# A GNN and 64 routed experts on one core: the crowded experts' products in split operands, and one activation path

## The chip, the core and the metric

The kernel runs on one core of a Trainium2 chip. The metric is the device time of one execution in microseconds (us). Before the change it is 1236.04 us, the median of 3 runs (1235.22 to 1237.42). In the text PE is the matrix engine (TensorE), PEld its weight loads, DVE the vector engine, ACT the scalar (activation) engine, POOL GpSimd, and SP the engine that issues most DMAs.

## The reference, cut to what matters

Shapes: `x` and `adj` are (32, 256, 256) fp32. There are 64 experts, with W1 (64, 256, 1024) and W2 (64, 1024, 256).

```python
x = x + gnn(layernorm(x), adj)          # three layers adj @ (x @ W) + b, relu on two
# then, on the layer norm of that, with T = 8192 tokens:
scores = x @ W_hash.T
buckets = jnp.mod(jnp.floor(scores * 8.0 + 0.0).astype(jnp.int32) + 0, 64)
flat_e = buckets[:, :2].reshape(-1)     # two experts for a token
C = 320                                 # rows an expert takes; what is over is dropped
h = jax.nn.gelu(jnp.einsum('ecd,edf->ecf', buf, W1) + b1[:, None, :], approximate=False)
y = jnp.einsum('ecf,efd->ecd', h, W2) + b2[:, None, :]
x = x + (mean of a token's two results, 0 for a dropped one)
```

## The kernel before

**First stage, the GNN (to about 420 us).** Sixteen pairs of graphs go through the three layers. Some of its products are already made as split products (`split_product`, L960): each operand is a high part of type `fp32r` and a remainder of the same type, and hi x hi + hi x lo + lo x hi are accumulated, three matmuls for one fp32 matmul. The others (`product`, L949) are plain fp32 matmuls. DVE also finds each token's two experts and its place in them, and POOL writes the rows to a list per expert in HBM (`rows_hbm`).

**Second stage, the experts (from about 420 us to the end).** Every engine runs a loop (`Fori`) of 16 rounds, with 4 places `u` in a round. Place u of round j is expert j + FIRST[u], that is 32+j, j, 16+j, 48+j. An expert has a class, read from a word in SBUF at the start of a round: narrow (at most 128 rows) or wide (more, worked as CAP = 320 rows). For each engine the code of both classes is there, and a branch picks one (`by_class`). For expert number i (0 to 63, in the order of execution) the steps are:

- `rows_in` on PE (L1058): transposes of the expert's rows, into two PSUM banks. `rows_out` on DVE (L907) copies them to `xt`.
- `up` on PE (L1074): for each of 8 blocks f of the hidden layer two fp32 matmuls (k = 0, 1), w1 stationary, the rows moving (128 or 320 columns), into one of 4 PSUM banks (`H_BANKS`). Block f waits until the gelu of block f-4 has emptied its bank.
- `gelus` on ACT (L614): 8 activations with the bias, one for a block, PSUM to `h` in SBUF, of 128 or 320 columns.
- `down` on PE (L1090): h stationary, w2 moving (256 columns): 8 fp32 matmuls for a narrow expert, 24 for a wide one (row blocks of 128, 128 and 64).
- `biases` on ACT (L626) make weight x bias. `results_out` on DVE (L923) makes weight x y + that. POOL (L497) adds the rows to the output in HBM by indirect DMA, one for each row block.

PE's order in a step i is up(i+1), rows_in(i+2), down(i). DVE's is rows_out(i+2), results_out(i). ACT's is gelus(i+1), biases(i). SP loads w1, w2, rows and bias for the expert four places on, each when its buffer comes free (`load_w1` after up, `load_w2` after down, `load_rows` after the results), and writes filler rows behind each expert's list (`fill`).

## Time and profile before

| | |
|---|---|
| median of 3 runs | 1236.04 us |
| profiled execution, its own time | 1234.25 us |
| its span in the trace | 1232.5 us |
| PE busy | 1115.5 us (91%) |
| ACT busy | 618.0 us (50%) |
| DVE busy | 424.3 us (34%) |
| POOL busy | 370.9 us (30%) |
| experts that are wide / narrow | 22 / 42 |

The span is what the trace covers, and the execution's own time is 1.75 us longer. The number of wide experts is read from the page: it lists 22 row loads of 260 KB (two blocks) and 42 of 130 KB. Busy time says how much an engine worked, not what it waited for. The chain of waits (section 4 of the page) says which engine's work ended each wait on the way to the end.

### The profile page before, as it was taken

What the parts mean: (1) busy time and instruction counts of PE and PEld (TensorE: products, weight loads), DVE (VectorE), ACT (ScalarE), POOL (GpSimd) and SP (SyncE); (2) the same over time, 40 slices, a digit from 0 to 9 for tenths busy, and PEclk for the clock granted to TensorE, in tenths of its full rate; (3) what the DMA queues carried; (4) which work ended last, traced back from release to release, by engine and by line L of the source; (5) the groups of instructions that cost most, each with busy time, mean ns of one, the idle gap of its engine ahead of it and who ended that gap; (6) DMA issues with size and microseconds to landing.
All of it is one profiled execution on the core that took longest, in us unless ns stands there. A gap on an engine that the chain in (4) does not pass through costs nothing.

```text
span 1232.5 us, 23643 instructions
## 1 busy us (share of the span) xinstructions
PE 1115.5 (91%) x6129; PEld 926.8 (75%) x6130; DVE 424.3 (34%) x1431; ACT 618.0 (50%) x1136; POOL 370.9 (30%) x424
## 2 busy tenths in 40 slices
PE   6699999999995299999999999999999999999995
PEld 5588888788785177877878778788777777777773
DVE  2488988989987301111101111111111111111010
ACT  3255555565553145546556556455445445455451
POOL 2145555555554302212112221211112221121121
PEclk9799999999998599999999999999999999999997
DMA  9423423223111148769869878868656666767631
GB/s 323 161 87 110 134 84 108 84 62 112 59 56 40 49 160 267 239 207 281 251 206 276 253 204 269 255 212 269 183 179 204 210 198 187 212 206 201 182 68 15
DMA packets 156789, 211.45 MB, mean 172 GB/s; under 512 B 11800, under 2 KB 137429, under 8 KB 155744
## 3 DMA queue, kind: packets, MB, share of 16 engines
q1 hardware_dynamic: 136800, 191.27, 47.6%
q0 software_dynamic: 19968, 19.94, 9.0%
q8 instruction: 9, 0.15, 0.0%
q14 instruction: 12, 0.10, 0.0%
HBM read 181.99 MB, written 47.26 MB: 186 GB/s over the span
## 4 chain that ended last, share of the span: by engine, by line
PE 80%; DVE 9%; issue 3%; SPq 2%; ACT 2%; POOL 1%; DMA 1%; POOLq 0%; ACTq 0%; DVEq 0%
PE ps L1090 31%; PE ps L1074 29%; PE ps L949 9%; PE ps L960 8%; PE ps L1058 2%; DVE rows L747 2%; DVE prod L754 2%; DVE adj_lo L686 1%; ACT h L614 1%; SPq L273 1%; DVE stats L656 1%; PE ps L986 1%; DVE s_lo L686 1%; ACT y_hi L517 1%; DMA x_in<-in_x_dram 1%
## 5 line engine op out<-in xcount | busy, mean ns | idle before, releaser
L1090 PE MATMUL ps<-w_sb,h 128*128 128x256 f32 (+1 forms) x1728 | 390.9, 382 | 2.8 <-issue 1.8
L1074 PE MATMUL ps<-xt,w_sb 128*128 128x128 f32 (+1 forms) x2048 | 365.2, 334 | 21.4 <-ACT h L614 20.8
L1074 PEld LDWEIGHTS ps<-xt,w_sb 128*128 128x128 f32 x2048 | 293.4, 192 | 92.3 <-ACT h L614 28.8
L1090 PEld LDWEIGHTS ps<-w_sb,h 128*128 128x128 f32 (+1 forms) x1728 | 302.7, 179 | 72.7 <-issue 8.4
L497 POOL DMA_INDIRECT out_dram<-y_out,row_i x104 | 159.2, 1531 | 646.1 <-DVE y_out L923 489.9
L614 ACT ACTIVATE h<-ps,eb_t 128x128 f32<-128x128 f32 (+1 forms) x512 | 198.4, 422 | 92.6 <-PE ps L1074 76.9
L614 ACT ACT_TABLE_LOAD x64 | 82.1, 1283 | 291.0 <-PE ps L1074 285.6
L420 POOL DMA_INDIRECT expert_rows<-payload,slot x128 | 136.0, 1062 | 101.6 <-DVE payload L826 37.3
L923 DVE SCALAR_TENSOR_TENSOR y_out<-ps,xr,y_bias 128x256 f32<-128x256 f32 x108 | 48.0, 478 | 339.3 <-PE ps L1090 339.3
L907 DVE COPY xt<-ps 128x256 f32<-128x256 f32 x64 | 36.0, 562 | 363.5 <-PE ps L1058 363.5
L949 PE MATMUL ps<-gw_sb,h_t 128*128 128x256 f32 x512 | 115.7, 379 | 0.0
L949 PEld LDWEIGHTS ps<-gw_sb,h_t 128*128 128x128 f32 x512 | 94.8, 190 | 11.6
L522 ACT ACTIVATE h_t<-ps,gb_sb 128x256 f32<-128x256 f32 x128 | 53.8, 472 | 64.2 <-PE ps L960 64.2
L626 ACT ACT_TABLE_LOAD x64 | 82.1, 1283 | 4.6 <-issue 3.7
L517 ACT CAST s_hi<-ps 128x512 fp32r<-128x512 f32 x64 | 37.5, 587 | 51.6 <-PE ps L949 51.6
L949 PE MATMUL ps<-adj_t,xn 128*128 128x256 f32 x256 | 61.6, 396 | 0.5
L960 PE MATMUL ps<-adj_hi,s_hi 128*128 128x256 f32 x128 | 38.3, 299 | 22.3 <-DVE s_lo L686 22.1
L428 POOL TENSOR_TENSOR rstd<-var_e,minus_half 128x4 f32<-128x4 f32 x32 | 33.3, 1040 | 83.5 <-DVE var_e L669 83.5
L949 PEld LDWEIGHTS ps<-adj_t,xn 128*128 128x128 f32 x256 | 49.1, 197 | 9.7 <-issue 3.1
L1058 PE MATMUL ps<-ident,xr 128*128 128x128 f32 x216 | 36.0, 273 | 17.4 <-DMA xr<-expert_rows 17.4
L626 ACT ACTIVATE y_bias<-eb_bc,xr 128x256 f32<-128x256 f32 x108 | 50.0, 502 | 1.0 <-DVE y_out L923 0.2
L686 DVE TENSOR_TENSOR s_lo<-ps,s_hi 128x512 fp32r<-128x512 f32 x64 | 43.9, 688 | 12.0 <-ACT s_hi L517 9.6
(112 smaller groups left out, 1104.9 us busy)
## 6 DMA issues: line engine op xcount, KB each, us to landing
w_sb<-in_L_ffn_W_dram SPq DMA_DIRECT2D x128, 1024.0 KB, 6.0
expert_rows<-spare_rows SPq DMA_DIRECT2D x64, 130.0 KB, 4.6
x_in<-in_x_dram SPq DMA_DIRECT2D x16, 512.0 KB, 6.3
adj_in<-in_adj_dram SPq DMA_DIRECT2D x16, 512.0 KB, 5.3
eb_bc<-in_L_ffn_b_dram SPq DMA_DIRECT2D x64, 128.0 KB, 5.4
out_dram<-x SPq DMA_DIRECT2D x16, 512.0 KB, 3.5
xr<-expert_rows SPq DMA_DIRECT2D x22, 260.0 KB
xr<-expert_rows SPq DMA_DIRECT2D x42, 130.0 KB
```

What stands on the lines that cost most here:

```text
L420: nc.gpsimd.indirect_dma_start(out=rows_hbm, out_offset=bass.IndirectOffsetOnAxis(ap=slot[:, c:c + 1], axis=0), in_=payload[:, k, t, :], i ...
L497: nc.gpsimd.indirect_dma_start(out=out, out_offset=bass.IndirectOffsetOnAxis(ap=row_i[0:m, u, c:c + 1], axis=0), in_=y_out[0:m, u, c, :], ...
L517: nc.scalar.copy(to, frm).then_inc(done, 1)
L522: last = nc.scalar.activation(to[:, g, hb, :], bank(b, g)[:, hb, :], ACT.Relu, bias=bias[:, hb:hb + 1])
L614: nc.scalar.activation(h[:, u % 2, f, 0:w], ps[:, H_BANK + f % H_BANKS, 0:w], ACT.Gelu, bias=eb1_t[:, f, bias]).then_inc(S["gelu_done"], 1)
L626: last = nc.scalar.activation(y_bias[0:m, at, :], eb2_bc[0:m, u, :], ACT.Copy, scale=xr[0:m, u, at, WEIGHT:WEIGHT + 1])
L686: nc.vector.tensor_tensor(lo[:, g, :, :], frm, hi[:, g, :, :].bitcast(fp32), ALU.subtract).then_inc(S[made_now], 1)
L949: last = nc.tensor.matmul(to[:, b, :], lhs(k, b), rhs(k), start=(k == 0), stop=(k == KD - 1))
L960: last = nc.tensor.matmul(to[:, b, :], lhs(l, k, b), rhs(m, k), start=(k == 0 and at == 0), stop=(k == KD - 1 and at == 2))
L1058: last = nc.tensor.transpose(XT_BANKS[:, k, at * P:at * P + m], xr[0:m, u, at, half(k)], ident[0:m, 0:m])
L1074: last = nc.tensor.matmul(ps[:, H_BANK + f % H_BANKS, 0:w], w1_sb[:, u, k, half(f)], xt[:, u % 2, k, 0:w], start=(k == 0), stop=(k == KD - 1))
L1090: last = nc.tensor.matmul(y_bank(at, m), h[:, u % 2, f, at * P:at * P + m], w2_sb[:, u, f, :], start=(f == 0), stop=(f == JF - 1))
```

## The change

For wide experts, both products become split products as in the GNN. `up` makes three one-pass matmuls from `w1_hi, w1_lo` and `xt_hi, xt_lo`, and `down` from `h_hi, h_lo` and `w2_hi, w2_lo`. The parts are made anew for every wide expert: w1 (both parts), the transposed rows and h on DVE, the high part of w2 on ACT and its low part on DVE. The low parts of w1 and w2 are written over the weights themselves. Narrow experts keep fp32 matmuls. The gelu is outside the branch now: all experts take activations of 320 columns, and one wait covers two blocks. Waits that both classes have stand ahead of the branch. SP and POOL know two classes, with the filler grown from 128 to 192 rows. The last round of ACT stands behind its loop.

```diff
-    FILL = P
+    FILL = P + P // 2
...
+            def w2_high(j, u, c):
...
+                def wide():
+                    if not (is_first(j) and u < 2):
+                        act.wait_ge(S["down_done"], i)
+                    act.wait_ge(w2_loaded[u], 16 * (j + 1))
+                    for part in range(2):
+                        fs = slice(part * JF // 2, (part + 1) * JF // 2)
+                        nc.scalar.copy(w2_hi[:, u % 2, fs, :], w2_sb[:, u, fs, :]).then_inc(S["w2_hi"], 1)
+                narrow_or_wide(act, c, narrow, wide)
-            def gelus(j, u, c):
+            def gelus(j, u):
...
+                for f in range(JF):
+                    if f % 2 == 0:
+                        act.wait_ge(S["hid_ps"], JF * i + f + 2)
+                    nc.scalar.activation(h[:, u % 2, f, :], ps[:, H_BANK + f % H_BANKS, 0:CAP], ACT.Gelu,
+                                         bias=eb1_t[:, f, bias]).then_inc(S["gelu_done"], 1)
...
+            def hidden_parts(j, u, c):
...
+                def wide():
+                    for part in range(2):
+                        fs = slice(part * JF // 2, (part + 1) * JF // 2)
+                        dve.wait_ge(S["w2_hi"], 2 * i + part + 1)
+                        nc.vector.tensor_tensor(w2_lo[:, u, fs, :], w2_sb[:, u, fs, :],
+                                                w2_hi[:, u % 2, fs, :].bitcast(fp32),
+                                                ALU.subtract).then_inc(S["w2_lo"], 1)
...
+                    for part in range(2):
...
+                        dve.wait_ge(S["gelu_done"], JF * i + (part + 1) * JF // 2)
+                        nc.vector.tensor_copy(h_hi[:, u % 2, fs, :], h[:, u % 2, fs, :]).then_inc(S["h_parts"], 1)
+                        dve.wait_ge(S["h_parts"], 4 * i + 2 * part + 1)
+                        nc.vector.tensor_tensor(h_lo[:, u % 2, fs, :], h[:, u % 2, fs, :],
+                                                h_hi[:, u % 2, fs, :].bitcast(fp32),
+                                                ALU.subtract).then_inc(S["h_parts"], 1)
...
             def rows_out(j, u, c):
...
+                def wide():
+                    up_done()
+                    dve.wait_ge(w1_loaded[u], 16 * (j + 1))
+                    for part in range(2):
+                        cols = slice(part * F // 2, (part + 1) * F // 2)
+                        nc.vector.tensor_copy(w1_hi[:, u % 2, :, cols],
+                                              w1_sb[:, u, :, cols]).then_inc(S["w1_parts"], 1)
...
+                        nc.vector.tensor_tensor(w1_lo[:, u, :, cols], w1_sb[:, u, :, cols],
+                                                w1_hi[:, u % 2, :, cols].bitcast(fp32),
+                                                ALU.subtract).then_inc(S["w1_parts"], 1)
+                    dve.wait_ge(S["xt_ps"], i + 1)
+                    nc.vector.tensor_copy(xt_hi[:, u % 2, :, :], XT_BANKS[:, :, 0:CAP]).then_inc(S["xt_parts"], 1)
...
                 for u in range(U):
+                    hidden_parts(*later(j, u, 1), c[u + 1])
                     rows_out(*later(j, u, 2), c[u + 2])
                     results_out(j, u, c[u])
...
             def up(j, u, c):
...
+                def wide():
+                    pe.wait_ge(S["xt_parts"], 2 * i + 2)
+                    for f in range(JF):
+                        if f % (JF // 2) == 0:
+                            pe.wait_ge(S["w1_parts"], 4 * i + 2 * f // (JF // 2) + 2)
+                        bank_free(f)
+                        for k in range(KD):
+                            for at, (wp, xp) in enumerate(((w1_hi[:, u % 2], xt_hi), (w1_hi[:, u % 2], xt_lo),
+                                                           (w1_lo[:, u], xt_hi))):
+                                last = nc.tensor.matmul(ps[:, H_BANK + f % H_BANKS, 0:CAP], wp[:, k, half(f)],
+                                                        xp[:, u % 2, k, :], start=(k == 0 and at == 0),
+                                                        stop=(k == KD - 1 and at == 2))
+                        last.then_inc(S["hid_ps"], 1)
...
             def down(j, u, c):
...
+                    for at, m in blocks(CAP):
+                        for f in range(JF):
+                            if at == 0 and f % (JF // 2) == 0:
+                                pe.wait_ge(S["w2_lo"], 2 * i + f // (JF // 2) + 1)
+                                pe.wait_ge(S["h_parts"], 4 * i + 2 * f // (JF // 2) + 2)
+                            for n, (hp, wp) in enumerate(((h_hi, w2_hi[:, u % 2]), (h_hi, w2_lo[:, u]),
+                                                          (h_lo, w2_hi[:, u % 2]))):
```

On ACT, the gelu of the first place in a round. Before, in the narrow branch (L612 to L614; REGISTER_ALU and ISA rows are waits and what reckons their values):

```order
L612 REGISTER_ALU
L613 ISA [waits down_done]
L614 REGISTER_ALU [waits hid_ps]
L614 ACT_TABLE_LOAD
L614 ACTIVATE h<-ps,eb_t 128x128
L613 REGISTER_ALU
L614 ISA [waits hid_ps]
L614 ACTIVATE h<-ps,eb_t 128x128
```

The same place now (L633 is `w2_high`, taken by wide experts, L645 the gelu of all):

```order
L630 ISA [waits down_done]
L633 CAST w_hi<-w_sb 128x1024 [waits w2_loaded1]
L633 CAST w_hi<-w_sb 128x1024
L235 UNCONDITIONAL_BRANCH
L641 REGISTER_ALU
L644 ISA [waits down_done]
L645 REGISTER_ALU [waits hid_ps]
L645 ACTIVATE h<-ps,eb_t 128x320
L645 ISA
L645 ACTIVATE h<-ps,eb_t 128x320
```

The two casts stand ahead of a wide expert's gelus, the table load is no longer in the loop, and the activations have 320 columns.

On DVE, the start of the first step of a round. Before, the copy of a narrow expert's rows (L907) is the first work there:

```order
L214 REGISTER_ALU x2
L214 COMPARE_AND_BRANCH
L905 ISA
L906 REGISTER_ALU [waits hid_ps]
L907 COPY xt<-ps 128x2x128 [waits xt_ps]
```

Now the parts of h of the expert that PE's `up` is at (L957 and L960, where that expert is wide) stand before that copy (L976):

```order
L959 ISA
L960 TENSOR_TENSOR h_lo<-h,h_hi 128x1280 [waits h_parts]
L956 REGISTER_ALU
L957 CAST h_hi<-h 128x1280 [waits gelu_done]
L959 REGISTER_ALU
L960 TENSOR_TENSOR h_lo<-h,h_hi 128x1280 [waits h_parts]
L228 UNCONDITIONAL_BRANCH
L225 REGISTER_ALU x2
L225 COMPARE_AND_BRANCH
L971 ISA
L975 REGISTER_ALU [waits hid_ps]
L976 COPY xt<-ps 128x256 [waits xt_ps]
```

The copy is queued behind the waits for the gelus (`gelu_done`) of the expert before it.

On PE, the start of a wide expert's `up` at the first place of a round. Before:

```order
L1068 REGISTER_ALU [waits w1_loaded1]
L1072 ISA [waits xt_sb]
L1074 MATMUL ps<-xt,w_sb 128x320 [waits gelu_done]
L1074 MATMUL ps<-xt,w_sb 128x320
L1072 REGISTER_ALU
L1074 MATMUL ps<-xt,w_sb 128x320 [waits gelu_done]
L1074 MATMUL ps<-xt,w_sb 128x320
L1072 REGISTER_ALU
L1074 MATMUL ps<-xt,w_sb 128x320 [waits gelu_done]
```

And now, one hidden block of it:

```order
L1177 ISA [waits xt_parts]
L1161 ISA [waits w1_parts]
L1182 MATMUL ps<-xt_hi,w_hi 128x320 [waits gelu_done]
L1182 MATMUL ps<-xt_lo,w_hi 128x320
L1182 MATMUL ps<-xt_hi,w_lo 128x320
L1182 MATMUL ps<-xt_hi,w_hi 128x320
L1182 MATMUL ps<-xt_lo,w_hi 128x320
L1182 MATMUL ps<-xt_hi,w_lo 128x320
L1161 REGISTER_ALU
```

Six one-pass matmuls stand in the place of two fp32 ones, behind waits for DVE's parts instead of for the load.

## Rows read from the trace of the kernel before

**Rows 1.** The page: span and busy time of the engines, and the chain's shares.

```profile
span 1232.5 us, 23643 instructions
PE 1115.5 (91%) x6129; PEld 926.8 (75%) x6130; DVE 424.3 (34%) x1431; ACT 618.0 (50%) x1136; POOL 370.9 (30%) x424
...
PE 80%; DVE 9%; issue 3%; SPq 2%; ACT 2%; POOL 1%; DMA 1%; POOLq 0%; ACTq 0%; DVEq 0%
```

**Rows 2.** Chain of waits in order of time: start us, us, engine and line.

```profile
525.12 8.61 PE ps L1074 x32
542.18 10.77 PE ps L1090 x48
570.00 8.61 PE ps L1074 x32
...
867.22 8.81 PE ps L1074 x32
884.74 10.70 PE ps L1090 x48
895.44 8.81 PE ps L1074 x32
```

**Rows 3.** Waits, whole trace: us in total, times, longest us.

```profile
PE ps L1074 <- ACT h L614: 20.8, 42, 0.7
```

**Rows 4.** Timeline, a narrow `up`: start us, us, engine, line, tiles.

```profile
716.72 1.95 PE L1074 MATMUL ps<-xt,w_sb 128*128 128x128 f32 x16
717.45 1.28 ACT L614 ACT_TABLE_LOAD   x1 [1.75 <-PE ps L1074]
718.74 2.97 ACT L614 ACTIVATE h<-ps,eb_t 128x128 f32<-128x128 f32 x8
719.16 2.05 PE L1074 MATMUL ps<-xt,w_sb 128*128 128x128 f32 x16 [0.49 <-ACT h L614]
721.05 0.38 PE L1058 MATMUL ps<-ident,xr 128*128 128x128 f32 x2
```

**Rows 5.** Groups by line and shape, 440 to 1232 us: busy us, mean ns of one.

```profile
L614 ACT ACTIVATE h<-ps,eb_t 128x320 f32<-128x320 f32 x172 | 86.4, 527 | 59.4 <-PE ps L1074 59.2
L907 DVE COPY xt<-ps 128x256 f32<-128x256 f32 x41 | 17.4, 425 | 250.6 <-PE ps L1058 250.6
L907 DVE COPY xt<-ps 128x640 f32<-128x640 f32 x21 | 17.3, 825 | 96.3 <-PE ps L1058 96.3
```

**Rows 6.** Timeline, three wide gelus back to back.

```profile
898.21 1.36 ACT L614 ACTIVATE h<-ps,eb_t 128x320 f32<-128x320 f32 x3
```

**Rows 7.** Timeline of PE in the GNN, split product of 256 columns.

```profile
303.44 0.28 PE L960 MATMUL ps<-y_hi,gw_lo 128*128 128x256 f32 x1
...
304.39 0.29 PE L960 MATMUL ps<-y_lo,gw_hi 128*128 128x256 f32 x1
```

**Rows 8.** Groups by line and shape, 60 to 400 us: elementwise work in the GNN.

```profile
L686 DVE TENSOR_TENSOR s_lo<-ps,s_hi 128x512 fp32r<-128x512 f32 x60 | 41.3, 688 | 9.2 <-ACT s_hi L517 6.7 <-issue 2.4
L704 DVE TENSOR_TENSOR xb<-x_in,gb_bc 128x1024 f32<-128x1024 f32 x14 | 17.1, 1225 | 3.3 <-DVE x L722 3.3
L551 ACT COPY payload<-rows 128x1024 f32<-128x1024 f32 x16 | 16.8, 1050 | 11.2 <-DMA expert_rows<-payload,slot 11.2
```

**Rows 9.** Windows: us, busy us of each engine, PEclk, DMA share, GB/s.

```profile
482.00:840.00 358.00, 344.68 (x1886) 283.95 (x1885) 42.77 (x112) 198.99 (x368) 73.51 (x48) 1.00 0.80 243
867.00:1177.00 310.00, 304.36 (x1493) 238.37 (x1492) 35.53 (x88) 149.40 (x264) 61.17 (x40) 1.00 0.66 195
...
549.00:552.00 3.00, 3.00 (x15) 1.78 (x14) 0.00 (x0) 0.00 (x0) 0.00 (x0) 1.00 0.00 0
...
558.00:561.00 3.00, 3.00 (x16) 2.64 (x15) 0.30 (x2) 1.78 (x2) 1.98 (x2) 1.00 1.10 310
```

**Rows 10.** Timeline, one of POOL's sends of results.

```profile
869.61 1.55 POOL L497 DMA_INDIRECT out_dram<-y_out,row_i  x1 [15.14 <-issue]
```

**Rows 11.** The page's DMA queues: packets, MB, share of 16 engines.

```profile
q8 instruction: 9, 0.15, 0.0%
```

More of the change, by code:

```diff
@@ L150, in gnn_then_hash_routed_experts @@
             prod = sb1("prod", [P, K * TPP, D])
+        xt = sb("xt", [P, 2, KD, P])
+        xt_hi = sb("xt_hi", [P, 2, KD, CAP], fp32r)
+        xt_lo = sb("xt_lo", [P, 2, KD, CAP], fp32r)
         h = sb("h", [P, 2, JF, CAP])
-        xt = sb("xt", [P, 2, KD, CAP])
+        w1_hi = sb("w1_hi", [P, 2, KD, F], fp32r)
+        w2_hi = sb("w2_hi", [P, 2, JF, D], fp32r)
+        h_hi = sb("h_hi", [P, 2, JF, CAP], fp32r)
+        h_lo = sb("h_lo", [P, 2, JF, CAP], fp32r)
         eb1_in = w1_sb[0:E, U - 1, 0, :]
@@ L1069, in body @@
                     for f in range(JF):
-                        if not (is_first(j) and u == 0 and f < H_BANKS):
-                            pe.wait_ge(S["gelu_done"], JF * i + f + 1 - H_BANKS)
+                        bank_free(f)
                         for k in range(KD):
-                            last = nc.tensor.matmul(ps[:, H_BANK + f % H_BANKS, 0:w], w1_sb[:, u, k, half(f)],
-                                                    xt[:, u % 2, k, 0:w], start=(k == 0), stop=(k == KD - 1))
+                            last = nc.tensor.matmul(ps[:, H_BANK + f % H_BANKS, 0:P], w1_sb[:, u, k, half(f)],
+                                                    xt[:, u % 2, k, :], start=(k == 0), stop=(k == KD - 1))
@@ L1079, in down, with narrow @@
+                by_class(pe, c, narrow, wide)
             def down(j, u, c):
                 i = U * j + u
-                def body(w):
+                def narrow():
                     pe.wait_ge(w2_loaded[u], 16 * (j + 1))
                     pe.wait_ge(S["y_made"], i + 1)
-                    for at, m in blocks(w):
-                        for f in range(JF):
-                            if at == 0:
-                                pe.wait_ge(S["gelu_done"], JF * i + f + 1)
-                            last = nc.tensor.matmul(y_bank(at, m), h[:, u % 2, f, at * P:at * P + m],
-                                                    w2_sb[:, u, f, :], start=(f == 0), stop=(f == JF - 1))
+                    for f in range(JF):
+                        pe.wait_ge(S["gelu_done"], JF * i + f + 1)
+                        last = nc.tensor.matmul(y_bank(0, P), h[:, u % 2, f, 0:P], w2_sb[:, u, f, :],
+                                                start=(f == 0), stop=(f == JF - 1))
+                    last.then_inc(S["down_done"], 1)
@@ new lines, in wide @@
+                def wide():
+                    pe.wait_ge(S["y_made"], i + 1)
+                    for at, m in blocks(CAP):
+                        for f in range(JF):
+                            if at == 0 and f % (JF // 2) == 0:
[3 more added lines that the diff above has]
+                                                          (h_lo, w2_hi[:, u % 2]))):
+                                last = nc.tensor.matmul(y_bank(at, m), hp[:, u % 2, f, at * P:at * P + m],
+                                                        wp[:, f, :], start=(f == 0 and n == 0),
+                                                        stop=(f == JF - 1 and n == 2))
@@ L1092, in body @@
                     last.then_inc(S["down_done"], 1)
-                by_class(pe, c, body)
+                narrow_or_wide(pe, c, narrow, wide)
             c0 = classes_in(mybir.EngineType.PE, 0)
```

130 lines of the change are left out of this document (81 added, 49 removed).

## The prediction, made before the changed kernel ran

> **What bounds the kernel now.** I read the page first: PE is busy 91% of the span and 80% of the chain that ended last is PE; DVE, ACT and POOL work a third to a half of the time [rows 1]. Then the chain in order of time. In the second stage it is one PE stretch after another, and only two patterns occur: a round of 44.88 us (525.12 to 570.00) with one wide expert and three narrow ones, and pairs of 28.22 us (867.22 to 895.44) of a wide and a narrow one [rows 2]. So a narrow expert takes (44.88 - 28.22) / 2 = 8.33 us and a wide one 28.22 - 8.33 = 19.89 us. 42 x 8.33 + 22 x 19.89 = 787 us, which is the second stage. In a wide expert the products are 8.61 us of `up` and 10.77 us of `down` [rows 2]. Then the waits: the one regular hole in PE is 20.8 us in 42 waits of `up` for a gelu [rows 3]. The timeline shows its cause: the narrow `up` starts at 716.72, ACT gets its first block 0.73 us later, loads an activation table for 1.28 us, and only then makes the gelu that frees the bank PE wants; PE stands 0.49 us [rows 4]. Last the DMA share by window, since the change shortens the time that the loads have: 0.80 over the first nine rounds, with stretches at 1.10 and at 0.00 inside one round [rows 9].
>
> **Wide products.** A 320-column fp32 matmul takes 8.61 / 16 = 538 ns, four streams of 134.5 ns. A 256-column one takes 10.77 / 24 = 449 ns, four of 112 ns [rows 2]. The one-pass split products of the GNN start every (304.39 - 303.44) / 8 = 119 ns at 256 columns [rows 7], so three cost 357 ns against 449, not three quarters of it.
> - `down`: 72 x 119 ns = 8.57 us for 10.77, gain 2.20 us. Floor 72 x 112 = 8.06 (gain 2.7).
> - `up`: 48 matmuls of 320 columns, of which there is no row. Floor 134.5 ns each (6.46 us, gain 2.15). Ceiling: the 7 ns that the row at 256 adds to its stream, taken twice for the waits between blocks, 148 ns (7.10 us, gain 1.5). I take 140 ns: 6.7 us, gain 1.9.
> A wide expert gains 4.1 us (3.7 to 4.85) on PE, if nothing is late.
>
> **The gelus.** The order shows no table load in ACT's loop any more, since no branch holds the gelu alone. In a narrow `up` the pair wait costs one block: a block is two matmuls, 0.50 us (1.95 / 4 in rows 4), so the first gelu starts at 0.73 + 0.50 = 1.23 us and, at 527 ns [rows 5], ends at 1.76. PE wants that bank at 4 x 0.50 = 1.99. Later gelus come every (1.36 - 0.53) / 2 = 0.42 us [rows 6], faster than PE's 0.50. The hole closes: 42 x 0.49 = 20.6 us. In a wide `up` ACT first makes two casts of 1024 elements, 1.05 us each by its copy [rows 8]: they run from the end of the last `down`, 0.1 to 2.2 us, the first gelu ends at 2.8, and PE wants its bank at 4 x 0.84 = 3.4. Nothing stalls. The wider gelus (0.53 for 0.37 us) lie in ACT's idle time: 8 of them, 4 us, in a step of 7.8.
>
> **What is late next: DVE, once for each wide expert.** It gets, for a wide one, six subtractions of two SBUF operands with 1024 elements or more, four casts and two PSUM reads of 640. A subtraction of 1024 costs 1.225 us [rows 8]; the slope from 512 to 1024, (1225 - 688) / 512 = 1.05 ns an element, gives 1.49 for 1280. For a cast from SBUF there is no row: 1.225 and 1.49 from above (one element a cycle, as everything DVE does here), half that slope, 0.7 and 0.85, from below. Sum: 6 subtractions 4 x 1.225 + 2 x 1.49 = 7.9, casts 3.1 to 5.4, PSUM 2 x 0.825 [rows 5]: 12.6 to 15.0 us. The neighbours of a wide expert are narrow ones, so it has 24 us. It is the order that makes it late. With t = 0 at the start of the wide `up`, a block each 0.84 us:
> - gelus 0 to 3 end at 4.6 (block 3 at 3.6, then two gelus); h_hi, h_lo of the first half to 7.1 (fast cast) or 7.7; the last gelu at 7.95; second half to 10.4 or 10.9; behind it the copy of the next, narrow expert's rows, 0.43 [rows 5], to 10.9 or 11.4.
> - PE: `up` to 6.7, transposes 0.4, `down` of the narrow expert 8 x 0.449 = 3.6, to 10.75. Then it wants that copy.
> PE waits 0.2 to 0.8 us: I take 0.5. The w1 parts and split rows of a wide expert are made a step earlier (5.0 + 1.65 us from about 0.8, its transposes being there at about 5), done by 7.7, before PE's 8.6. The low half of w2 is ready at 3.7, long before.
>
> **The sum**, against the profiled execution, 1234.25 us (span 1232.5 + 1.75; the median is 1.8 us above it): 22 x (4.1 - 0.5) = 79.2, narrow 20.6, together 99.8 us. 1234.25 - 99.8 = 1134.5, and with the median's 1.8: **1136 us**. Row loads (two blocks of 260 KB become three for the few experts between 128 and 256 rows), a filler half as large again and the copied last ACT round I cost at nothing: DMA that PE doesn't wait for.
>
> **A rule of the skill on ports.** POOL's sends take 1.55 us each [rows 10] and fall just where DVE begins the parts. The Trainium skill, in "SBUF — State Buffer", section "Who interferes with whom", says that a DVE instruction in a two-port mode, or one with two SBUF inputs against a GpSimd instruction that reads SBUF, waits until the other has finished. By it nearly all of DVE's new work could be held. No run here shows that: DVE's one two-input row [rows 8] has the slope of the others. The same notes, in "VectorE: DVE Perf Modes", section "Mode 2×_2P — use both read ports for one tensor", give an fp32 copy within SBUF two elements a cycle; by it my casts are the fast ones and the stall is 0.2 us, 6 us less in all.
>
> **Rivals.**
> 1. *DVE gets held by POOL's sends.* A wide expert's three sends are 4.7 us and a narrow one's 1.55; if one or two land on the chain from the gelus to the copy, PE waits 2 to 3.5 us for a wide expert instead of 0.5: 33 to 66 us given back, 1169 to 1202. For: every send starts just after the results, when the new work starts. Against: the first half of that work (w2's low part) has 1 us to spare and the last gelus come 6 us later, when a narrow expert's send is over.
> 2. *The loads bound the first nine rounds.* A round's DMA work is 0.80 x 44.9 = 36 us [rows 9], 37 with the larger filler, and the forecast's round is 44.9 - 3.6 - 1.5 = 39.8 us: 0.93 of the engines. The narrow stretches are at 1.10 already and the wide `down` at 0.00, so a backlog forms in one and drains in the other. If 1 to 3 us of a round leak out: 9 to 27 us, 1145 to 1163. Against: loads run four experts ahead, 31 us, and PE never waits for one after the first.
> 4. *The table loads stay*, so that the change doesn't do what it says for ACT. Then a narrow expert's first gelu ends at 1.23 + 1.28 + 0.53 = 3.04, PE stands 1.05 us, not 0.49: the 20.6 us gained become 24 lost, and wide ones lose some 0.6 us: 1136 + 44 + 14 = 1194.
> 5. *Slower.* The hi and lo chains come one after another before each product: DVE can't work ahead of PE, w1's parts (6.7 us) and h's parts (4 us) both stand on the path. Place: `rows_out` of a wide expert queued behind a late `results_out`. It decides from 5.0 us of exposed DVE work for a wide expert (4.1 + 20.6 / 22); with all 10.7 us exposed, 1236 - 111 + 235 = 1360. Against: DVE is busy 12% of the second stage now (42.77 of 358 us, rows 9), and each part has most of a step's head start.
>
> **How the numbers follow.** Forecast, 1120 to 1150: 0.64 (own range from gains of 3.7 to 4.85 and stalls of 0.2 to 0.8). Below it (floors reached, no stall: 22 x 4.85 + 21 = 127 us, down to 1109): 0.04. Rival 1: 0.11. Rival 2: 0.09. Rival 3: 0.04. Rival 4: 0.03. Rival 5: 0.05. The range runs from 1116, near the floors, to 1170, which takes in rival 2 and the light end of rivals 1 and 3; what is left out is about 0.17. A difference of 0.2% (2.5 us) is what a measurement here can tell. Faster: 0.94. Within it: 0.01, where part of rival 5 or a mixture of rivals would end. Slower: 0.05.
>
> **What would show it.** In the profile after: no ACT_TABLE_LOAD in the loop; no wait of the narrow `up` for gelus; wide products at 119 ns (`down`) and about 140 ns (`up`) from start to start; PE waiting for the copy of a narrow expert's rows after each wide `up` + narrow `down`, 22 times about 0.5 us; pairs of 24.2 us and rounds of 39.8. DVE's casts show which of my two prices holds. The forecast is wrong if PE waits for loads (rival 2), if DVE instructions last longer beside POOL's sends (rival 1), if the instruction queue moves some megabytes (rival 3), or if the wide matmuls start more than 150 ns apart.

## The result, and the profile after

The changed kernel takes **1160.47 us** (median of 4 runs, 1160.03 to 1162.66), the kernel before 1235.63 us in the same measurement (1234.86 to 1237.42). The ratio is 0.9399, with a 95% interval of 0.9388 to 0.9411. The forecast was 1136 with a range of 1116 to 1170: the direction held and so did the mechanism of the split products, but 25 of the 100 us that it promised are missing. The time lies outside 1120 to 1150, which the forecast had from its own terms. It lies inside the stated range, which had been widened for the rivals; as none of those came in this kernel, that part is luck. In the profiled executions the span falls from 1232.5 to 1158.0 us.

The page after, which answers to [rows 1] and [rows 11]:

```profile
span 1158.0 us, 25592 instructions
PE 1039.9 (90%) x7009; PEld 956.3 (83%) x7010; DVE 677.2 (58%) x1673; ACT 528.4 (46%) x1053; POOL 406.4 (35%) x428
...
q8 instruction: 10, 0.16, 0.1%
q14 instruction: 12, 0.10, 0.0%
...
PE 69%; DVE 11%; issue 6%; ACT 4%; SPq 3%; DVEq 3%; DMA 1%; POOL 1%; ACTq 0%; POOLq 0%
```

PE's busy time has fallen by as much as the span, DVE's has risen by 253 us, and PE is still the chain. The chain of waits after, in order of time (start us, us, engine and line); it answers to [rows 2]:

```profile
522.39 7.03 PE ps L1182 x48
...
538.08 8.73 PE ps L1211 x72
...
563.41 7.03 PE ps L1182 x48
...
834.25 7.03 PE ps L1182 x48
...
850.41 8.69 PE ps L1211 x72
...
1082.29 7.04 PE ps L1182 x48
```

A round of one wide and three narrow experts is now 563.41 - 522.39 = 41.02 us (it was 44.88, and 39.8 forecast); a pair is (1082.29 - 834.25) / 10 = 24.80 us over ten pairs (28.22; 24.2 forecast). Half their difference is a narrow expert: 8.11 us, 0.22 less than before, where 0.49 was expected. A wide one is 24.80 - 8.11 = 16.69, 3.20 us less, where 3.6 was expected. 22 x 3.20 + 42 x 0.22 is 79.6 us; 74.5 is the difference of the spans, so 5 us were lost outside the pattern, in the first pass for what the trace shows (below).

Waits of PE and of its weight loads, whole trace (us in total, times, longest us), the ones that matter, against [rows 3]:

```profile
PEld ps L1150 <- issue: 17.4, 62, 0.5
...
PE ps L1211 <- issue: 6.4, 11, 2.5
PE ps L1150 <- issue: 5.9, 21, 0.3
PE ps L1169 <- DVE xt L976: 5.9, 21, 0.3
...
PE ps L1197 <- ACT h L645: 2.7, 10, 0.4
```

The 20.8 us of waits of `up` for gelus are gone. In their place the weight loads of the transposes (L1150) wait 62 times for nothing that the profile shows ("issue"). PE itself stands idle in 41 of these steps: 5.9 us ahead of the transposes, 2.7 ahead of a narrow `down` (L1197) and, without the longest wait, 3.9 ahead of a wide one (L1211), 12.5 us in all. The kernel before has such waits in its trace too, but fewer and shorter ones:

```profile
PEld ps L1058 <- issue: 3.8, 22, 0.3
```

```profile
PE ps L1090 <- issue: 1.8, 9, 0.2
```

The timeline of two narrow steps after, against [rows 4] (start us, us, engine, line, tiles, idle time before it and its releaser):

```profile
546.64 3.83 PE L1169 MATMUL ps<-xt,w_sb 128*128 128x128 f32 x32
...
547.84 3.71 ACT L645 ACTIVATE h<-ps,eb_t 128x320 f32<-128x320 f32 x8 [8.30 <-PE ps L1169]
550.48 0.43 PE L1150 MATMUL ps<-ident,xr 128*128 128x128 f32 x2
...
551.17 3.72 PE L1197 MATMUL ps<-w_sb,h 128*128 128x256 f32 x16 [0.26 <-ACT h L645]
...
558.84 0.92 PE L1150 MATMUL ps<-ident,xr 128*128 128x128 f32 x6 [0.29 <-issue]
```

The gelu starts 1.20 us after the product (1.23 was worked out), there is no table load, and the 32 matmuls run through in 3.83 us without the hole. But the next things on PE, the transposes or the `down` behind them, now start 0.26 to 0.29 us late. (The gelu named beside the 0.26 is one of the next expert, and `down` doesn't wait for it in the code; it only ended at that time.)

DVE's new work by line and shape (busy us, mean ns of one), against the prices from [rows 5] and [rows 8]:

```profile
L960 DVE TENSOR_TENSOR h_lo<-h,h_hi 128x1280 fp32r<-128x1280 f32 x44 | 65.7, 1493 | 1.5
L988 DVE TENSOR_TENSOR w_lo<-w_sb,w_hi 128x1024 fp32r<-128x1024 f32 x44 | 53.9, 1226 | 1.5
...
L957 DVE CAST h_hi<-h 128x1280 fp32r<-128x1280 f32 x44 | 36.9, 839 | 34.7 <-ACT h L645 34.5
L984 DVE CAST w_hi<-w_sb 128x1024 fp32r<-128x1024 f32 x44 | 30.4, 692 | 22.3 <-PE ps L1169 21.5 <-issue 0.8
```

### The profile page after: what moved, and what is told of

It is laid out like the page before. It is cut to its first block, busy times and chain, and to the rows that moved or that the text cites. A ratio compares the mean times of both kernels' runs of the same rounds, so it can differ in the third digit from the quotient of the medians.

```text
span 1158.0 us, 25592 instructions
## 1 busy us (share of the span) xinstructions
PE 1039.9 (90%) x7009; PEld 956.3 (83%) x7010; DVE 677.2 (58%) x1673; ACT 528.4 (46%) x1053; POOL 406.4 (35%) x428
## 4 chain that ended last, share of the span: by engine, by line
PE 69%; DVE 11%; issue 6%; ACT 4%; SPq 3%; DVEq 3%; DMA 1%; POOL 1%; ACTq 0%; POOLq 0%
PE ps L1211 17%; PE ps L1182 13%; PE ps L1169 11%; PE ps L1041 9%; PE ps L1052 8%; PE ps L1197 7%; ACT h L645 3%; DVEq L977 2%; PE ps L1150 2%; DVE rows L785 2%; DVE prod L792 2%; DVE h_hi L957 2%; DVE adj_lo L724 2%; SPq L281 1%; DVE stats L694 1%
## 5 line engine op out<-in xcount | busy, mean ns | idle before, releaser
L510 POOL DMA_INDIRECT out_dram<-y_out,row_i x108 | 195.3, 1809 | 534.8 <-DVE y_out L1013 336.1
L645 ACT ACTIVATE h<-ps,eb_t 128x320 f32<-128x320 f32 x512 | 237.2, 523 | 276.8 <-PE ps L1169 223.7
L1169 PEld LDWEIGHTS ps<-xt,w_sb 128*128 128x128 f32 x1344 | 158.4, 193 | 15.9 <-issue 14.7
L1169 PE MATMUL ps<-xt,w_sb 128*128 128x128 f32 x1344 | 164.1, 281 | 6.0 <-DVE xt L976 5.9
L1197 PE MATMUL ps<-w_sb,h 128*128 128x256 f32 x672 | 154.0, 382 | 2.7 <-ACT h L645 2.7
L1211 PE MATMUL ps<-w_hi,h_hi 128*128 128x256 f32 (+1 forms) x528 | 150.8, 286 | 4.8 <-issue 3.8
L1211 PE MATMUL ps<-w_lo,h_hi 128*128 128x256 f32 (+1 forms) x528 | 149.1, 282 | 2.5 <-issue 2.5
L1211 PE MATMUL ps<-w_hi,h_lo 128*128 128x256 f32 (+1 forms) x528 | 148.6, 281 | 0.0
L1197 PEld LDWEIGHTS ps<-w_sb,h 128*128 128x128 f32 x672 | 124.3, 190 | 20.9 <-ACT h L645 5.0
L1182 PE MATMUL ps<-xt_hi,w_hi 128*128 128x320 f32 x352 | 110.8, 315 | 1.4 <-ACT h L645 1.4
L1182 PE MATMUL ps<-xt_hi,w_lo 128*128 128x320 f32 x352 | 108.5, 308 | 0.0
L633 ACT CAST w_hi<-w_sb 128x1024 fp32r<-128x1024 f32 x44 | 43.9, 1046 | 119.8 <-PE ps L1211 84.6
L1211 PEld LDWEIGHTS ps<-w_hi,h_hi 128*128 128x128 f32 (+1 forms) x528 | 90.8, 172 | 8.2 <-issue 7.5
L1211 PEld LDWEIGHTS ps<-w_hi,h_lo 128*128 128x128 f32 (+1 forms) x528 | 90.8, 172 | 2.6 <-issue 2.6
L1211 PEld LDWEIGHTS ps<-w_lo,h_hi 128*128 128x128 f32 (+1 forms) x528 | 90.6, 172 | 0.0
```

The costliest lines, as they stand in the source:

```text
L510: nc.gpsimd.indirect_dma_start(out=out, out_offset=bass.IndirectOffsetOnAxis(ap=row_i[0:m, u, c:c + 1], axis=0), in_=y_out[0:m, u, c, :], ...
L633: nc.scalar.copy(w2_hi[:, u % 2, fs, :], w2_sb[:, u, fs, :]).then_inc(S["w2_hi"], 1)
L645: nc.scalar.activation(h[:, u % 2, f, :], ps[:, H_BANK + f % H_BANKS, 0:CAP], ACT.Gelu, bias=eb1_t[:, f, bias]).then_inc(S["gelu_done"], 1)
L1169: last = nc.tensor.matmul(ps[:, H_BANK + f % H_BANKS, 0:P], w1_sb[:, u, k, half(f)], xt[:, u % 2, k, :], start=(k == 0), stop=(k == KD - 1))
L1182: last = nc.tensor.matmul(ps[:, H_BANK + f % H_BANKS, 0:CAP], wp[:, k, half(f)], xp[:, u % 2, k, :], start=(k == 0 and at == 0), stop=(k = ...
L1197: last = nc.tensor.matmul(y_bank(0, P), h[:, u % 2, f, 0:P], w2_sb[:, u, f, :], start=(f == 0), stop=(f == JF - 1))
```

## The experiments

Theory A is the prediction's: what PE waits for is what it loses, so closing the 0.49 us hole gives 42 x 0.49 = 20.6 us. Theory B: between a narrow `up` and its `down` PE's instruction sequencer has to pass two branches, the waits and the transposes, and what it can't do ahead shows as idle time; the hole hid some of it. Each kernel was timed five times or more, beside the kernel before, and the ratios are to that. No row shows how far the sequencer is ahead; B is tested by the times that it gives.

The total of a kernel mixes the steady pattern with the first pass, which differs by some us from kernel to kernel. So it helps to have both parts for each run. A round is the mean of seven, a pair the mean of ten, in us from wide `down` to wide `down` in the chain of waits:

| kernel | round (1 wide, 3 narrow) | pair (1 wide, 1 narrow) |
|---|---|---|
| before | 44.87 | 28.22 |
| before, activation path alone | 44.43 | 28.04 |
| before, six waits more | 45.57 | 28.22 |
| changed | 41.01 | 24.80 |
| changed, old gelus | 49.7 (49.0 to 50.3) | 26.3 |
| changed, old gelus, one wait for two | 45.3 (44.9 to 46.4) | 27.2 |
| changed, two-way gelus | 40.14 | 24.48 |
| changed, transposes first | 40.7 | 24.35 |
| changed, six waits more | 41.8 | 24.82 |
| changed, both improvements | 41.0 (39.7 to 43.4) | 24.02 |
| the same, six waits more | 40.6 (39.7 to 41.1) | 24.03 |
| the same, fill ahead | 41.2 (39.5 to 44.0) | 24.04 |
| only `up` split | 42.76 | 26.46 |
| only `down` split | 42.65 | 26.40 |

**The activation path alone**, in the kernel before:

```
+ gelus(j, u): no branch; activation over 0:CAP; one wait for two blocks
+ biases: waits ahead of the branch, two-way branch; last round peeled
  (products, transposes, DVE, SP, POOL as before)
```

> The kernel before, with only ACT changed: gelus of 320 columns outside the branch, one wait for two blocks, no table load in the loop, last round behind the loop. PE's and DVE's code as before. Theory A (the prediction's): the 0.49 us hole of the 42 narrow experts was lost time, so it gives 20.6 us: 1215. Theory B: PE's sequencer, which must get through a branch and its waits between up, transposes and down, used the hole to run ahead, and without it the gaps stand open further on (0.29 us before the transposes, 0.38 more before down): a narrow expert gains 0.2 us at most, 8 us in all: 1227 or more, with no wait for gelus in up but idle time put down to issue ahead of the transposes and of down.

Measured 1229.24 us (1228.18 to 1229.61), ratio 0.9953 (0.9939 to 0.9967): 6 us, not 20. Its waits have no `up` waiting for a gelu after the first, and instead:

```profile
PEld ps L1063 <- issue: 17.3, 62, 0.5
```

```profile
PE ps L1095 <- ACT h L612: 7.9, 20, 0.5
...
PE ps L1063 <- issue: 5.8, 21, 0.3
```

These are the rows of the changed kernel again, without any split product: PE loses the hole's 20.8 us and gets 13.7 us of idle time in 41 steps, where it had 1.8 in 9. The prediction's term for the narrow experts is refuted at its own place.

**The changed kernel with the old gelus** (three-way branch, one wait for each gelu, 128 columns for a narrow expert):

```
- gelus: one path, 0:CAP, wait for two blocks
+ by_class(act, c, body(P), body(CAP)); wait_ge(hid_ps, JF*i + f + 1) for each f
```

> The changed kernel, with the gelus as before: by class, narrow ones of 128 columns, a wait for each block, a table load before the first. Theory A: the hole comes back at 0.49 us for each narrow expert (20.6 us), and a wide one, whose first gelu ends at 2.1 + 1.3 + 0.5 = 3.9 us and not at 2.6, stands some 0.3 to 0.5 us (7 to 11 us): 1188 to 1192. Theory B: narrow ones lose only 0.2 us each (8 us), wide ones the same 7 to 11: 1175 to 1180.

Measured 1255.53 us (1253.91 to 1256.83), ratio 1.0163 (1.0149 to 1.0177). Both theories missed by over 60 us, and the kernel is slower than before. The page shows something that no other run has, and the timeline a wide `up` beside it:

```profile
q14 instruction: 84, 0.69, 0.2%
```

```profile
537.63 1.28 ACT L633 ACT_TABLE_LOAD   x1 [5.30 <-issue]
538.92 1.99 ACT L633 CAST w_hi<-w_sb 128x1024 fp32r<-128x1024 f32 x2
541.99 1.28 ACT L645 ACT_TABLE_LOAD   x1 [1.08 <-issue]
...
543.87 0.63 PE L1183 MATMUL ps<-xt_hi,w_hi 128*128 128x320 f32 x1 [6.25 <-ACT h L645]
```

ACT's instructions are fetched again in the loop (0.69 MB where the others have 0.09 to 0.11), ACT stands idle 5.3 us for "issue", and two table loads enclose the casts. Which of the two costs how much needed a run of its own.

**The same with one wait for two gelus**, which takes ACT's round from 294 to 262 instructions in the program's order and leaves the table loads:

```
  by_class(act, c, body(P), body(CAP))
- wait_ge(hid_ps, JF*i + f + 1) for each f
+ if f % 2 == 0: wait_ge(hid_ps, JF*i + f + 2)
```

> The changed kernel with the gelus by class in the old three-way branch, so that each is again preceded by a table load and each narrow one has 128 columns, but with one wait for two gelus: ACT's round is 262 instructions, against 294 in the variant with one wait per gelu that took 1255.5 us and fetched its instructions anew in each round, 286 in the kernel before and 142 in the changed one. If the length of the round did it (instructions fetched anew beyond some length), this one stays short enough: 1155 to 1175, with the table loads costing no more than the old hole, and the instruction queue at its 0.1 MB. If the table loads did it: 1240 to 1256, with the instruction queue as small as it was.

Measured 1230.37 us (1229.26 to 1232.77), ratio 0.9965 (0.9954 to 0.9977). The instruction queue is back at 0.11 MB, and 25 us are gone. That is a net figure, since the run changes two things. The wide `up` waits for gelus 30.5 us in 23 waits instead of 70.2 (whole trace), which is where the fetch showed, and a round is 4.3 us shorter. The narrow `up` waits 38.3 us in 41 waits instead of 20.0, which is the price of one wait for two gelus when a table load stands before them; the pairs are 1 us longer, in part for it. So the repeated fetch cost more than 25 us; by the rounds, nine times 4.3, nearer 40. (The kernel before has 286 instructions in this round and 0.10 MB; how close it stood to the edge wasn't known.) The time lies between the two expected ranges, and the table loads cost far more than the old hole. The timeline of a wide `up`, and the granted clock in a window of it (us, busy us of PE, weight loads, DVE, ACT, POOL, clock, DMA share, GB/s):

```profile
576.45 1.28 ACT L633 ACT_TABLE_LOAD   x1 [1.88 <-PE ps L1199]
...
577.74 2.00 ACT L633 CAST w_hi<-w_sb 128x1024 fp32r<-128x1024 f32 x2
...
579.76 1.28 ACT L646 ACT_TABLE_LOAD   x1
581.05 1.78 ACT L646 ACTIVATE h<-ps,eb_t 128x320 f32<-128x320 f32 x4
...
581.63 0.42 PE L1184 MATMUL ps<-xt_hi,w_hi 128*128 128x320 f32 x1 [1.78 <-ACT h L646]
```

```profile
583.00:586.30 3.30, 3.30 (x15) 3.30 (x14) 2.19 (x2) 0.95 (x2) 0.00 (x0) 0.50 0.24 74
```

Table load, two casts, table load: 4.6 us of ACT stand before the first gelu of a wide `up`. PE waits 1.78 us, and 1.3 us after that wait its granted clock falls to 0.50, 1.2 GHz, for 3.3 us. This wide `up` takes 10.8 us (575.99 to 586.79) where the changed kernel needs 7.0. It is one of the dear ones: the chain of waits has the second half of `up` at 5.3 us in 6 of 22 and at 3.8 in the other 16, with the same wait of 1.78 us before the one at 536.74.

```profile
536.74 3.79 PE ps L1184 x24
...
581.63 5.33 PE ps L1184 x24
```

**Gelus by class in a two-way branch**, the changed kernel otherwise. Against the kernel just above this differs only in `narrow_or_wide` for `by_class`, two ways instead of three. Its trace has no table load in the loop:

```
+ narrow_or_wide(act, c, lambda: body(P), lambda: body(CAP))
      activation(h[..., 0:w], ps[..., 0:w])
```

> The changed kernel, with gelus of 128 columns for narrow experts (a branch with two ways, still without a table load, pair waits kept). Theory A: nothing waits for these gelus, so no change: 1160. Theory B: PE's last block of up is released by the gelu four blocks back; with gelus 0.37 us apart and not 0.45 it is released some 0.4 us earlier, the sequencer has more lead, and the gaps after up (0.29 and 0.38 us) shrink: 8 to 17 us less, 1143 to 1152.

Measured 1148.28 us (1146.13 to 1149.66), ratio 0.9297 (0.9284 to 0.9309). That is 12 us less than the changed kernel, as theory B said, and 82 us less than with the three-way branch. A round and a pair now give (40.14 - 24.48) / 2 = 7.83 us for a narrow expert, 0.50 less than before the change: as much as the hole of 0.49. PE's transposes wait less behind the shorter gelus, and PE's own 21 waits there (5.9 us) are gone:

```profile
PEld ps L1152 <- issue: 8.6, 42, 0.3
```

**Transposes first**, the changed kernel otherwise:

```
- up(*later(j, u, 1), c[u + 1]);  rows_in(*later(j, u, 2), c[u + 2])
+ rows_in(*later(j, u, 2), c[u + 2]);  up(*later(j, u, 1), c[u + 1])
  (DVE: rows_out ahead of hidden_parts in the same way)
```

> The changed kernel with another order: PE makes the transposes of expert i+2 before up(i+1) and not after it, DVE copies or splits those rows before it makes the parts of h. The wait of PE for DVE's copy after each wide up (0.26 us, 22 times, 6 us) should go. Theory B adds: the transposes' branch and waits now stand behind down, whose matmuls are slow enough for the sequencer to be ahead, so one of the two gaps after up goes too, 0.2 to 0.3 us for each of 64 experts (13 to 19 us): 1136 to 1142. Theory A: only the 6 us: 1154. Rival: the rows are wanted 4 us earlier, and with the DMA at 0.88 of its share PE waits for them: above 1160, with waits of the transposes for xr.

Measured 1149.76 us (1148.06 to 1150.42), ratio 0.9311 (0.9298 to 0.9324): 11 us less than the changed kernel, in the direction of B, but not its size. The trace says why it isn't more. The transposes want their rows earlier, and 7 waits for the load are there (`20.1` with the first one of 15.7, which all kernels have):

```profile
PE ps L1150 <- DMA xr<-expert_rows: 20.1, 7, 15.7
...
PE ps L1182 <- issue: 7.9, 14, 0.7
```

The changed kernel has 17.6 in 2, so the rows cost only 2.5 us more. The second row is the larger part: behind the transposes, which now stand ahead of `up`, PE is idle for "issue" before 14 of the wide `up`s. The gap has moved there. Of the 11 us some 3 lie in the first pass.

**Six satisfied waits** ahead of each narrow `down`, to price what the sequencer passes; once in the changed kernel, once in the kernel before:

```
+ for pad in range(6):
+     pe.wait_ge(S["hid_ps"], JF * i + pad + 1)     # all long reached
```

> The changed kernel with six more waits, all on counts long reached, ahead of each of the 42 narrow down products on PE, and nothing else. Theory A (the prediction's: only waits that are still open cost, and the hole was 0.49 us of waiting for a gelu): a wait that is already satisfied costs nothing, 1160 within 2 us. Theory B (without the hole PE's sequencer has no lead left, and each instruction that it passes between two products shows as idle time of PE): the six waits, with the register arithmetic of each, take some 0.2 to 0.5 us in full each of the 42 times, 1168 to 1182.

> The kernel before with the same six satisfied waits ahead of each narrow down product, and nothing else. Theory A: nothing, 1235 within 2 us. Theory B: the up product's stall for the gelus gives the sequencer no lead at its end either, but the two eights of its matmuls run behind the last bank wait, and the first gelu that down waits for comes late there, so that part of the same instructions is hidden: less than what the changed kernel pays, 1235 to 1245.

Measured: in the changed kernel 1164.71 us (1164.26 to 1167.49; ratio 0.9435, 0.9422 to 0.9448), 4.2 more; in the kernel before 1242.22 us (1241.14 to 1243.09; ratio 1.0057, 1.0044 to 1.0071), 6.6 more. Satisfied waits do cost, which theory A excludes. The totals seem to say that they cost less in the changed kernel, but 2.4 us is at the edge of what these intervals can tell, and the first pass is mixed in: with the pads it lacks the wait of 2.5 us for "issue" that the changed kernel has in it (below). The steady part is clearer. A round takes 45.57 us for 44.87 in the kernel before, and 41.8 for 41.0 in the changed one; the pairs don't change (28.22 and 28.22, 24.80 and 24.82). So six waits cost 0.70 us a round with the hole and 0.8 without it, and only where a narrow `down` follows a narrow `up`; behind a wide `up`, as in the pairs, they cost nothing. The hole hides at most 0.1 us of them. B in the form "the hole gives the sequencer its lead" has fallen.

**Both improvements together** (two-way gelus and transposes first):

> The changed kernel with both single improvements: gelus of 128 columns for narrow experts in a two-way branch (alone 1148.3), and the transposes ahead of the up product, with the copies out of them first on DVE (alone 1149.8). If the two close different gaps, their gains add: 1137 to 1140. If both close the same gap (the sequencer's lead in a narrow step), the second adds little: 1143 to 1149. Theory A has no gap left for either, and would say 1160.

Measured 1143.53 us (1139.86 to 1146.89), ratio 0.9253 (0.9235 to 0.9272). The two gains of 12 and 11 us add to 17, just inside the range expected for one and the same gap. But the pattern says otherwise: in the pairs the gains do add (0.32 and 0.45 us alone, 0.78 together), while in the rounds with three narrow experts nothing of them is left, 41.0 us as in the changed kernel. Where nothing waits for rows, the pairs show what the order is worth. From the chain of waits:

```profile
819.51 8.55 PE ps L1213 x72
...
828.28 7.01 PE ps L1184 x48
...
876.33 7.01 PE ps L1184 x48
```

Two pairs take 876.33 - 828.28 = 48.05 us, 24.0 each, just under the forecast's 24.2. But the rounds with three narrow experts now wait for rows:

```profile
707.77 3.95 DMA expert_rows<-spare_rows
712.04 6.96 DMA xr<-expert_rows
...
720.30 7.21 PE ps L1184 x48
```

**The same pads in this kernel**, where `down` follows `up` at once:

> The variant with both improvements (1143.5) with the six satisfied waits ahead of each narrow down product (the changed kernel took 4.2 us longer with them, the kernel before 6.6). If such instructions cost their time wherever they stand: 4 to 7 us more, 1147 to 1151. If PE's sequencer has a lead in this order of the work (the narrow down product follows the up product at once, and the trace shows no idle time in the narrow steps): they are hidden, 1142 to 1145.

Measured 1142.56 us (1139.47 to 1144.33), ratio 0.9249 (0.9235 to 0.9263): no cost in the total. But it isn't hidden on PE. The trace has a wait of the narrow `down` that the kernel without pads lacks, once behind every narrow `up`:

```profile
PE ps L1201 <- PE ps L1171: 5.6, 20, 0.4
```

The 5.6 us come back because PE waits less for rows: 19.5 us in all for 26.7 without the pads. So a narrow product before them doesn't cover the six waits, 0.28 us of them show; the rounds hide that, being bound by the loads. The sequencer's lead that the expectation assumed isn't shown by the unchanged total.

**The fill one slot ahead of its load**, on top of both improvements:

```
- fill(j + 1, u, n[u])
+ if not (final and u == U - 1): fill(*later(j + 1, u, 1), n[u + 1])
```

> The variant with both improvements (1143.5) and, beside, SP issues the filler rows of an expert one slot earlier than the load of its rows. In that variant PE waited for rows in the rounds with one wide expert (L1152 <- DMA xr: 9.1 us in 8 waits) and started the wide up product late behind them (6.1 in 11), and the chain of waits went through a fill of 4 to 5 us and then a load of 7 us, one after the other. If this chain is what is left: those waits go, 15 us at most and, by the ten rounds' excess of some 0.9 us over four expert slots without a wait (40.2 to 40.8 against 39.3), 1132 to 1139. If the transfers themselves are what takes the time (the DMA queues full, not the order of the issues): no change, 1142 to 1146.

Measured 1143.81 us (1140.24 to 1147.1), ratio 0.9257 (0.924 to 0.9274): nothing gained. The fill is no longer in the chain, and the load itself takes its place, from the results that free the buffer to the transposes at 642.31:

```profile
632.62 0.49 DVE y_out L1018
633.51 8.67 DMA xr<-expert_rows
```

A load of 7 to 9 us started when a narrow step of 7.3 us begins can't be ready at its end. The prediction's second rival, harmless in the changed kernel, is the bound of the rounds once PE is faster. Whether the load takes that long because the queues are busy (a DMA share of 0.88 here) wasn't tested.

**One split at a time**, to size the wide terms. First only `up` split; `down` is one fp32 product again, and the parts of w2 and h are left out on ACT and DVE:

```
- w2_high(...), hidden_parts(...)
- for hp, wp in ((h_hi, w2_hi), (h_hi, w2_lo), (h_lo, w2_hi)): matmul(...)
+ matmul(y_bank(at, m), h[...], w2_sb[...])
```

> The changed kernel with only the wide up product split; the wide down product is one product of full-precision operands again, and the copies and subtractions for it on ACT and DVE are left out. Theory P (the split is worth the difference of the matmuls on PE, and nothing else of it is on the path): 22 times 10.77 - 8.69, 46 us over the changed kernel, 1203 to 1209. Rival (the parts made on DVE and ACT for down hold something else up): less than that, under 1200.

Then only `down` split; the wide `up` and the copy of its rows are as before:

```
- for wp, xp in ((w1_hi, xt_hi), (w1_hi, xt_lo), (w1_lo, xt_hi)): matmul(...)
+ matmul(ps[..., 0:CAP], w1_sb[...], xt[...])
```

> The changed kernel with only the wide down product split; the wide up product is one product of full-precision operands again, and the parts of W1 and of the rows are left out on DVE. Theory P: 22 times 8.6 - 7.03, 35 us, less up to 6 us if PE's waits for the copies out of the transposes go with the second copy: 1189 to 1195. Rival (the gelus of the split up product come late for the split down product, or DVE's work for up holds the rest up): under 1186.

Measured: 1198.11 us with only `up` split (1196.75 to 1199.42; ratio 0.9703, 0.969 to 0.9716), 1196.54 with only `down` (1194.93 to 1197.44; ratio 0.9685, 0.9672 to 0.9698). The split of `down` is thus worth 37.6 us in the changed kernel, where the matmuls alone say 46, and that of `up` 36.1, where they say 35. The rounds show it: 625.69 - 582.94 = 42.75 us from wide `down` to wide `down` in the first, 628.99 - 586.37 = 42.62 in the second, against 41.0. Theory P holds for `up`. For `down` the rival does, with 8 us less than the matmuls say, and the trace names most of it: with `down` unsplit PE's 21 waits for DVE's copy (5.9 us in the changed kernel, 5.5 with only `down` split) aren't there. DVE's parts of h hold up the copy of the next rows, the stall that the prediction had foreseen.

## Why the prediction was right, and where it wasn't

- **What bounds the kernel.** Right: PE was the chain before and is after, and the time came out of PE's busy time (75.6 us less).
- **`down`, 72 x 119 ns.** Right: 8.69 to 8.73 us for the predicted 8.57, so 121 ns for each matmul in the mean. The 0.14 us more for each wide expert are 3 us in all.
- **`up`, 48 x 140 ns.** The price was too low: 7.03 / 48 = 146.5 ns, inside its bounds of 134.5 to 148 but at the dear end. At 256 columns the measured 119 ns stand 12 ns over 256 cycles of 2.4 GHz, at 320 columns 146 ns stand 12 to 13 over 320; taking the 12 as a constant would have given 145. That is 0.33 us for each wide expert, 7 us in all. The error was to compare with the fp32 streams of 112 ns, which hold part of that constant already, and not with the clock.
- **DVE's work and the stall.** The durations fit: subtractions of 1226 and 1493 ns (1225 and 1490 worked out), PSUM reads 818 and 825 (825). The casts are the fast ones, 692 and 839 ns, so the rule of the Trainium skill in "VectorE: DVE Perf Modes", section "Mode 2×_2P — use both read ports for one tensor", agrees with the trace, and the stall comes nearer to the 0.2 us worked out by it: 21 waits of 0.28 (5.9 us) are there, for the 0.5 that I took. 5 us better than forecast.
- **The narrow hole, 20.6 us.** This is the step that failed. "The hole closes" was right, "42 x 0.49" wasn't: a narrow expert gained 0.22 us, and the activation path alone gave 6 us in the kernel before. With it PE stands idle about 0.3 us in each of 41 steps, ahead of the transposes or of `down`, where it stood 1.8 us in 9. It isn't the time of the instructions passed as such, since pads cost nearly as much with the hole as without it (0.70 and 0.8 us a round). The sentence "The wider gelus lie in ACT's idle time" was the concrete mistake, a cost put at nothing: ACT had the time, but with gelus of 128 instead of 320 columns the kernel is 12 us faster, 0.28 for each narrow expert, and the 0.49 are there. With the transposes first the gap moves ahead of the wide `up`. How a gelu's width makes PE late is open: in the code neither the transposes nor `down` wait for the last gelus of the `up` before them. In the old order of the work the traces with the hole have 22 such waits of the weight loads, those without it 62 or 63, and 42 shorter ones with the short gelus; the padded kernels don't explain it.
- **The edits at nothing.** Mostly right. PE waited for rows only at the start, twice as in the kernel before (17.6 us for 17.4), at a DMA share of 0.88 in the first windows (0.80 before). Not foreseen was the first pass: PE waits 1.41 us for a gelu, then 2.55 us for "issue" in the first wide `down`, and 1.3 us after that the granted clock falls to 0.50 for about 3 us. The first round takes 46.1 us from `up` to `up`, 5 more than the others (in the kernel before it is 1.3 more), and 42.3 in the changed kernel with pads, which lacks that wait. That it is a first fetch of instructions is a guess.

```profile
435.26 0.41 PE L1182 MATMUL ps<-xt_hi,w_hi 128*128 128x320 f32 x1 [1.41 <-ACT h L645]
...
454.15 0.28 PE L1211 MATMUL ps<-w_lo,h_hi 128*128 128x256 f32 x1 [2.55 <-issue]
```

```profile
455.80:458.60 2.80, 2.80 (x15) 2.80 (x14) 0.00 (x0) 0.00 (x0) 0.00 (x0) 0.50 0.15 57
```

The balance of the missing 25 us: narrow experts 11.3 (42 x (0.49 - 0.22)), wide ones 8.8 (22 x (3.60 - 3.20)), first pass 5. Within the wide ones `up` is 7 and `down` 3, the smaller stall gives 5 back, and 4 stay without a name, 0.17 us for each. The narrow term was tested by runs that leave parts of it out, and so were the two wide ones; the first pass is read from the trace. The prediction's own range, 1120 to 1150, was also narrower than its terms: gains of 3.7 to 4.85 and stalls of 0.2 to 0.8 give 1113 to 1152.

- **Rival 1 (DVE held by POOL).** It didn't happen, and the trace has the reverse. DVE's copies and results keep their durations (421 ns for the 425 of [rows 5], 479 for 478), while POOL's sends last longer, off the path: 1809 ns in the mean for 1531 in the kernel before:

```profile
L510 POOL DMA_INDIRECT out_dram<-y_out,row_i x108 | 195.3, 1809 | 534.8 <-DVE y_out L1013 336.1
```

  The Trainium skill, in "SBUF — State Buffer", section "Who interferes with whom", has the engine wait that comes second to the shared ports; here the wait, if it is one, was POOL's. With only `up` split the sends take 1555 ns and with only `down` split 1713, so most of it goes with the parts for `down`.
- **Rival 2 (loads).** Not in the changed kernel; it shows in the variants with the transposes first, most where PE is fastest.
- **Rival 3 (instruction memory).** Not for PE: 0.16 MB. It was the right worry on the wrong engine: ACT's round fell into it when it had 294 instructions, for 25 us net and about 4 in a round.
- **Rival 4 (table loads stay).** Not in the changed kernel. The run with them took 1230 us and not 1194: the narrow stall was right (0.93 us measured, 1.05 worked out), the wide one was put at 0.6 us and is 1.3 in the mean and 1.78 at the longest, with the slow clock behind it in 6 of 22.

The prediction added two gains. The runs show that they don't add. Path alone 1229, splits with table loads 1230, both 1160: each alone gives some 6 us, together 75. (The run with table loads isn't quite the old path: it waits for two gelus at a time, which lengthens its narrow waits.) Of the 69 us that `up` waits for gelus in it, 38 are in narrow experts and 31 in wide ones, against 20.8 in the kernel before. So the single activation path is there for more than the old hole: in the wide `up` it spares two table loads around two casts before the gelus.

## What to carry to other kernels

Before you count an idle gap as gain, look at what stands behind it on the same engine: if that is short work between two branches, another gap may open there, and reordering can move it once more. Read the steady part and the first pass apart, and look at the waits even where a total doesn't change: a cost can be there and be paid back by a shorter wait elsewhere. When one engine gets new work, ask which of its old costs (here table loads in a three-way branch, and the length of its loop) become critical with it, and price the parts of a change together. A load that is early enough today is so for today's pace: after each gain look at its slack again.

## What the hardware showed that I had not expected

- The one form of a branch decides 82 us: gelus in a three-way branch 1230.4 us, with table loads of 1.28 us in the loop, in a two-way branch 1148.3, with none and the same activations.
- A loop of 294 instructions on ACT is fetched anew (84 packets, 0.69 MB), one of 286 and one of 262 are not (12 and 13 packets).
- After some waits of PE of 1.8 to 2.6 us the granted clock fell to 0.50 for about 3 us, so that the stall cost more than its length: 12 matmuls at 267 instead of 146 ns are 1.5 us more behind one wait of 1.78, and nothing more behind another of the same length. It happened in 6 of 22 wide `up`s.
- Six satisfied waits ahead of a product cost nothing behind a product of 7 us (pairs 24.80 and 24.82 us) and up to 0.8 us a round where the products before them are short.
- The fastest kernels are the three with both improvements, 1142.6 to 1143.8 us, 0.925 of the time before; they can't be told from each other.
